# The closing MLP's interpolation moves from the tokens into its weights

## The diff under test

The product with an interpolated input is split: `W*(x + m*(before - x))` becomes `((1-m)*W)*x + (m*W)*before`, with m a factor for each input feature. ScalarE makes both scaled copies of Wfk and Wfr once (`init_mix`, eight operations on 128 x 256; the scale 1-m comes from one small VectorE operation). `before` is the same buffer `xe`, read one column earlier. Each key step has 8 matmuls in place of 4. The gate, whose stationary operand are the tokens, takes one sequence of 64 tokens at a time, since the shifted view is not one stretch across sequences: 16 matmuls on 64 columns of the array in place of 4 on 128, alternating between the two halves of the output's partitions. The VectorE steps for the difference and the two inputs go away in all groups. `wkv_sum` takes four slices at a time in groups 0 to 2, and the slices are stored in the order 0, 2, 1, 3, 4, 6, 5, 7 so that four of them lie in four different sets of 32 partitions. The order of all engines' lists is new; the steps are otherwise the same.

```diff
+IN_FOURS = GROUPS - 1
-J_AT = [0, 2, 4, 6, 1, 3, 5, 7]
+J_AT = [0, 2, 1, 3, 4, 6, 5, 7]
...
+        def both(name, i, n, a, b):
+            before = [(w_before(name, k, a, b), seqs(xe[:, i], n)[:, k, :, 0:SEQ]) for k in range(HALF)]
+            now = [(w(name, k, a, b), seqs(xe[:, i], n)[:, k, :, 1:]) for k in range(HALF)]
+            return [pair for k in range(HALF) for pair in (now[k], before[k])]
...
             def wkv_sum(q, n):
-                until(s_prod, S2 * n + SET * (q + 1))
+                many = RJ if n < IN_FOURS else SET
+                until(s_prod, S2 * n + many * (q + 1))
...
-                for k in range(SET):
-                    j = SET * q + k
+                for k in range(many):
+                    j = many * q + k
...
             def ffn_key(_, n):
-                until(s_key_in, n + 1)
-                features_out(claim("ffn_key", n), "Wfk", 0, feat(xk, n), cols_=width(n)).then_inc(s_fk_mm, 1)
...
+                for m in range(HALF):
+                    pairs = both("Wfk", 1, n, m * P, (m + 1) * P)
+                    for k, (weight, src) in enumerate(pairs):
+                        last = mm(ps[:, m], weight, src, k == 0, k == len(pairs) - 1)
...
             def ffn_key_last(_, n):
-                for k in range(HALF):
-                    until(s_key_in, n + 1 + k)
+                for k in range(2 * HALF):
+                    if k % 2 == 0:
+                        until(s_l1_h[1], n + 1 + k // 2)
                     for m in range(HALF):
-                        last = mm(ps[m][:, 0:width(n)], w("Wfk", k, m * P, (m + 1) * P), xk[:, k, cols(n)], k == 0, k == HALF - 1)
+                        weight, src = both("Wfk", 1, n, m * P, (m + 1) * P)[k]
+                        last = mm(ps[m], weight, src, k == 0, k == 2 * HALF - 1)
...
             def ffn_gate(_, n):
-                until(s_gate_in, n + 1)
-                tokens_out(claim("ffn_gate", n), "Wfr", feat(xr, n), cols_=width(n)).then_inc(s_fr_mm, 1)
...
+                pairs = both("Wfr", 1, n, 0, E)
+                for t in range(TT):
+                    for k, (weight, src) in enumerate(pairs):
+                        for b in range(2):
+                            last = mm(ps[b * SEQ:(b + 1) * SEQ, t, :], src[:, 2 * t + b, :], weight, k == 0, k == len(pairs) - 1,
+                                      skip_group_check=True)
...
+            def init_mix(_, n):
+                act.wait_ge(s_init_keys, 1)
+                for name, (mix, _, cols_) in SHIFTED.items():
+                    act.wait_ge(s_w_loaded[3 if name == "maa_w1" else 5], 16)
+                    for k in range(HALF):
+                        A(w_before(name, k, 0, cols_), w(name, k, 0, cols_), ACT.Copy, scale=vec(mix, k))
+                    for k in range(HALF):
+                        at = V_AT[mix] - V_AT["maa_x"] + k
+                        last = A(w(name, k, 0, cols_), w(name, k, 0, cols_), ACT.Copy, scale=keep[:, at:at + 1])
+                    last.then_inc(s_w_mixed, 1)
...
-            def shift_last(h, n):
...
-            def lerp_key_last(h, n):
...
-            def lerp_key(_, n):
...
-            def lerp_gate(_, n):
```

More of the change, by code:

```diff
@@ L73 @@
 ROW = 16
-J_AT = [0, 2, 4, 6, 1, 3, 5, 7]
+J_AT = [0, 2, 1, 3, 4, 6, 5, 7]
+SHIFTED, SHIFTED_COLS = {}, 0
+for _name, _mix, _n in [("Wfk", "mix_k", E), ("Wfr", "mix_r", E)]:
+    SHIFTED[_name] = (_mix, SHIFTED_COLS, _n)
+    SHIFTED_COLS += HALF * _n
 C_IDENT, C_PAR, C_HEADS, C_ONES, C_SEL = 0, P, P + 2, P + 2 + JJ * 32, 2 * P + 2 + JJ * 32
@@ L85 @@
     "pe": """
[L86 to L115, removed]
@@ L141 @@
-    kvr_out.0.3 kvr_out.1.3 state_in.3.3 ffn_square.0.2 decay_exp.0.3 ffn_tanh.0.2 kvr_out.2.3 gate_tanh.0.3 square.0.3
-    fold.0.3 normed.4.3 ffn_relu.0.3 ffn_relu.1.3 ffn_tanh.0.3""",
+    warm.0.0:0 warm.1.0:1 warm.2.0:0 warm.3.0:1 norm_turn.0.0:0 warm.4.0:1 key.0.0:2 query.0.0:1 norm_turn.0.1:0
+    scores.0.0:2345 scores_rest.0.0 key.0.1:0 value.0.0:3 query.0.1:4 probs_turn.0.0:3 probs_turn.1.0:5 weigh.0.0:34
+    weigh.1.0 probs_turn.2.0:5 probs_turn.3.0:0 weigh.2.0 weigh.3.0 scores.0.1:0521 scores_rest.0.1 attended_turn.0.0:4
@@ new lines @@
+    attention_out.0.0:0 key.1.0:2 value.0.1:1 value.1.0:0 norm_turn.1.0:2 query.1.0:4 probs_turn.0.1:2 probs_turn.1.1:1
+    scores.1.0:5367 scores_rest.1.0 probs_turn.2.1:1 weigh.0.1:24 probs_turn.3.1:5 weigh.1.1 weigh.2.1 weigh.3.1 key.1.1:7
+    probs_turn.4.0:2 attended_turn.0.1:4 weigh.4.0:20 attention_out.0.1:5 probs_turn.5.0:4 probs_turn.6.0:6 probs_turn.7.0:3
+    weigh.5.0 weigh.6.0 weigh.7.0 attended_turn.1.0:2 norm_turn.1.1:0 attention_out.1.0:3 query.1.1:0 value.1.1:3
+    norm_turn.2.0:0 scores.1.1:7264 scores_rest.1.1 mlp_up.0.0:0 mlp_up.1.0:2 mlp_up.2.0:3 mlp_up.3.0:2 mlp_down.0.0:4
@@ new lines @@
+    mlp_down.1.0 mlp_down.2.0 mlp_down.3.0 probs_turn.4.1:2 norm_turn.0.2:3 probs_turn.5.1:6 probs_turn.6.1:4 weigh.4.1:20
+    weigh.5.1 weigh.6.1 probs_turn.7.1:4 norm_turn.3.0:6 weigh.7.1 query.0.2:4 lora_in.0.0:6 attended_turn.1.1:0
+    mix.0.0:2375 attention_out.1.1:0 kvr.0.0:3 decay_in.0.0:0 kvr.1.0:3 decay_out.0.0:05 spread.0.0:37 kvr.2.0:0
+    norm_turn.2.1:7 key.0.2:3 mlp_up.0.1:7 mlp_up.1.1:4 value.0.2:0 mlp_up.2.1:7 bonus.0.0:3 scores.0.2:5261 scores_rest.0.2
+    mlp_down.0.1:4 mlp_down.1.1 wkv_sum.0.0:0 mlp_up.3.1:7 wkv_sum.1.0 gate_in.0.0:5 heads_turn.0.0:2 mlp_down.2.1 key.1.2:7
@@ new lines @@
+    probs_turn.0.2:6 mlp_down.3.1 probs_turn.1.2:6 weigh.0.2:03 y_turn.0.0:2 value.1.2:6 wkv_out.0.0:4 probs_turn.2.2:2
+    probs_turn.3.2:5 weigh.1.2 weigh.2.2 weigh.3.2 norm_turn.3.1:5 attended_turn.0.2:0 norm_turn.4.0:5 attention_out.0.2:3
+    lora_in.0.1:0 mix.0.1:3724 ffn_key.0.0:5 norm_turn.1.2:4 kvr.0.1:2 query.1.2:4 decay_in.0.1:2 scores.1.2:7630
+    scores_rest.1.2 decay_out.0.1:24 spread.0.1:71 kvr.1.1:6 ffn_gate.0.0:3 kvr.2.1:5 probs_turn.4.2:2 probs_turn.5.2:4
+    norm_turn.0.3:3 ffn_value.0.0:7 probs_turn.6.2:1 probs_turn.7.2:3 weigh.4.2:42 weigh.5.2 weigh.6.2 weigh.7.2 key.0.3:5
@@ new lines @@
+    attended_turn.1.2:2 query.0.3:4 attention_out.1.2:2 bonus.0.1:5 scores.0.3:4316 scores_rest.0.3 gate_in.0.1:2
+    value.0.3:4 norm_turn.2.2:5 wkv_sum.0.1:3 mlp_up.0.2:0 mlp_up.1.2:1 mlp_up.2.2:5 mlp_down.0.2:1 mlp_up.3.2:5 wkv_sum.1.1
+    mlp_down.1.2 heads_turn.0.1:6 mlp_down.2.2 probs_turn.0.3:3 probs_turn.1.3:5 mlp_down.3.2 probs_turn.2.3:5
+    probs_turn.3.3:2 weigh.0.3:34 weigh.1.3 weigh.2.3 weigh.3.3 y_turn.0.1:6 key.1.3:2 norm_turn.3.2:6 attended_turn.0.3:4
+    wkv_out.0.1:3 attention_out.0.3:4 lora_in.0.2:2 value.1.3:3 mix.0.2:2467 norm_turn.1.3:5 norm_turn.4.1:1 query.1.3:2
@@ new lines @@
+    kvr.0.2:3 scores.1.3:2176 scores_rest.1.3 kvr.1.2:3 decay_in.0.2:1 spread.0.2:32 decay_out.0.2:71 kvr.2.2:6
+    probs_turn.4.3:4 ffn_key.0.1:3 probs_turn.5.3:2 probs_turn.6.3:7 probs_turn.7.3:4 weigh.4.3:36 weigh.5.3 weigh.6.3
+    weigh.7.3 bonus.0.2:4 attended_turn.1.3:3 attention_out.1.3:6 gate_in.0.2:3 ffn_gate.0.1:6 norm_turn.2.3:3 wkv_sum.0.2:1
+    mlp_up.0.3:7 ffn_value.0.1:6 mlp_up.1.3:3 mlp_up.2.3:7 wkv_sum.1.2 mlp_down.0.3:4 heads_turn.0.2:7 mlp_down.1.3
+    mlp_up.3.3:6 mlp_down.2.3 y_turn.0.2:7 mlp_down.3.3 wkv_out.0.2:7 warm.5.0:4 warm.6.0:6 norm_turn.3.3:6 warm.7.0:4
@@ new lines @@
+    norm_turn.4.2:4 lora_in.0.3:6 mix.0.3:7132 ffn_key.0.2:4 kvr.0.3:3 kvr.1.3:4 decay_in.0.3:3 spread.0.3:21
+    decay_out.0.3:37 spread.1.3:24 ffn_gate.0.2:1 kvr.2.3:3 spread.2.3:12 spread.3.3:47 gate_in.0.3:3 wkv_sum.0.3:7
+    warm.8.0:4 bonus.0.3:2 wkv_sum.1.3 warm.9.0:4 wkv_sum.2.3 wkv_sum.3.3 warm.10.0:2 heads_turn.0.3:2 wkv_fold.0.3:73
+    ffn_value.0.2:4 y_turn.0.3:1 wkv_out.0.3 warm.11.0:4 warm.12.0:3 norm_turn.4.3:3 ffn_key_last.0.3:47 ffn_gate.0.3:3
+    ffn_value.0.3:74""",
+    "act": """
@@ new lines @@
+    norm.0.0 normed.0.0 norm.0.1 key_out.0.0 query_out.0.0 normed.0.1 key_out.0.1 value_out.0.0 probs_exp.0.0 probs_exp.1.0
+    query_out.0.1 probs_out.0.0 probs_out.1.0 probs_exp.2.0 probs_exp.3.0 probs_out.2.0 probs_out.3.0 attended.0.0
+    key_out.1.0 probs_exp.0.1 norm.1.0 normed.1.0 probs_exp.1.1 value_out.0.1 query_out.1.0 probs_out.0.1 probs_out.1.1
+    probs_exp.2.1 probs_exp.3.1 probs_out.2.1 probs_out.3.1 value_out.1.0 probs_exp.4.0 probs_out.4.0 attended.0.1
+    probs_exp.5.0 probs_exp.6.0 probs_exp.7.0 probs_out.5.0 probs_out.6.0 probs_out.7.0 norm.1.1 attended.1.0 normed.1.1
@@ new lines @@
+    key_out.1.1 query_out.1.1 norm.2.0 normed.2.0 value_out.1.1 gelu.0.0 gelu.1.0 init_exp.0.0 gelu.2.0 gelu.3.0
+    probs_exp.4.1 probs_exp.5.1 probs_exp.6.1 norm.0.2 probs_out.4.1 probs_out.5.1 probs_out.6.1 probs_exp.7.1 normed.0.2
+    probs_out.7.1 normed.3.0 lora_out.0.0 attended.1.1 kvr_out.0.0 state_in.0.0 decay_tanh.0.0 kvr_out.1.0 decay_exp.0.0
+    norm.2.1 state_in.1.0 normed.2.1 kvr_out.2.0 query_out.0.2 gelu.0.1 key_out.0.2 state_in.2.0 init_mix.0.0 gelu.1.1
+    state_in.3.0 gelu.2.1 value_out.0.2 square.0.0 gelu.3.1 gate_tanh.0.0 probs_exp.0.2 probs_exp.1.2 probs_out.0.2
```

(109 more changed lines are left out.)

137 lines of the change are left out of this document (16 added, 121 removed).

## The program it belongs to

```python
x1 = x + og * g @ Wo.T
xc = _ln(x1, ln2_w, ln2_b)
sx2 = concatenate([state[:, 0:1] - xc[:, :1], xc[:, :-1] - xc[:, 1:]], axis=1)
xk2 = xc + sx2 * ffn_maa_k          # per feature
xr2 = xc + sx2 * ffn_maa_r
rr = sigmoid(xr2 @ Wfr.T)
kk = square(relu(xk2 @ Wfk.T))
return x1 + rr * (kk @ Wfv.T)
```

## The kernel as it stood

| | |
|---|---|
| time, median of 3 | 333.1 us |
| profiled execution, its time / its span | 333.29 / 331.2 us |
| TensorE matmul busy | 301.7 us, 91% |
| VectorE busy | 259.3 us, 78% |
| ScalarE, GpSimd busy | 163.5 us, 49%; 105.9 us, 32% |
| mean granted TensorE clock | 0.985 |
| VectorE: `shift`, `lerp_key`, `lerp_gate` and their `_last` forms, closing MLP | 3.4 + 3.8 + 4.7 = 11.9 us in 21 instructions |
| TensorE idle, 100 to 260 us | 5.5 of 160 us |
| VectorE idle, 100 to 260 us | 15.1 of 160 us |

### Profiler output for the unedited kernel

The page is one execution under the profiler, slowest core; times in us unless marked ns, Lnnn a source line. Parts: engine busy times, 40 slices in busy tenths (PEclk is TensorE's granted clock), DMA queues, the critical chain, the costliest instruction groups (busy, mean ns, idle before and its releaser), DMA issues. The chain is left out here.

```text
span 331.2 us, 6349 instructions
## 1 busy us (share of the span) xinstructions
PE 301.7 (91%) x2382; PEld 226.7 (68%) x2382; DVE 259.3 (78%) x539; ACT 163.5 (49%) x344; POOL 105.9 (32%) x112
## 2 busy tenths in 40 slices
PE   7889897999999999889999999999899979959855
PEld 3668686778867868767897779767656845524534
DVE  4094697274667999995999999799998579799674
ACT  2673878358535715744854673366525221610211
POOL 5063863144155123329715210367140010010000
PEclk9999999799999999999999999999999999977999
DMA  7676600010007001002500000007000000000000
GB/s 200 242 288 212 204 22 2 0 35 0 2 34 191 1 2 34 0 1 92 133 2 0 2 1 2 33 33 190 2 0 32 3 0 2 1 0 0 3 32 32
DMA packets 9262, 17.08 MB, mean 52 GB/s; under 512 B 2192, under 2 KB 5520, under 8 KB 8720
## 3 DMA queue, kind: packets, MB, share of 16 engines
q1 hardware_dynamic: 9232, 16.68, 16.2%
HBM read 14.84 MB, written 1.84 MB: 50 GB/s over the span
## 5 line engine op out<-in xcount | busy, mean ns | idle before, releaser
L663 PE MATMUL bank<-hT,W 128*128 128x256 f32 x224 | 52.1, 383 | 2.6 <-ACT hT L1000 2.5
L663 PEld LDWEIGHTS bank<-hT,W 128*128 128x128 f32 x224 | 41.9, 191 | 11.6 <-ACT hT L1000 5.9
L1450 DVE TENSOR_TENSOR_SCAN wkv<-dec,wkv 128x512 f32<-128x512 f32 x32 | 38.5, 1218 | 0.0
L663 PE MATMUL bank<-xm,W 128*128 128x256 f32 (+1 forms) x160 | 36.8, 399 | 0.3 <-POOL xm L1651 0.3
L1634 POOL TENSOR_TENSOR probs<-probs,mask1b 128x512 f32<-128x512 f32 x16 | 22.8, 1446 | 39.1 <-DVE probs L1296 39.1
L663 PEld LDWEIGHTS bank<-xm,W 128*128 128x128 f32 (+1 forms) x160 | 25.9, 181 | 12.1 <-issue 6.5
L1296 DVE TENSOR_TENSOR probs<-bank,mask 128x512 f32<-128x512 f32 x32 | 20.6, 680 | 13.9 <-issue 7.7
L663 PE MATMUL bank<-W,hidden 128*128 128x256 f32 x128 | 29.7, 381 | 0.0
L1608 POOL TENSOR_TENSOR rstd<-var_eps,minus_half 128x2 f32<-128x2 f32 x8 | 5.6, 698 | 73.5 <-DVE var_eps L1270 73.5
L663 PEld LDWEIGHTS bank<-W,hidden 128*128 128x128 f32 x128 | 23.8, 190 | 4.9 <-ACT hidden L1088 1.1
L1301 DVE TENSOR_REDUCE row_max<-probs 128x8 f32<-128x512 f32 x32 | 21.5, 676 | 6.6 <-POOL probs L1634 6.6
(11 more groups left out here) (146 smaller groups left out, 583.9 us busy)
## 6 DMA issues: line engine op xcount, KB each, us to landing
wkv<-v_rows SPq DMA_DIRECT2D x18, 256.0 KB, 4.4
...
```

The lines of the kernel that those rows point to most:

```text
L663: return nc.tensor.matmul(o, lhsT, rhs, start=start, stop=stop, **kw)
L1450: v.tensor_tensor_scan(line, lines(dec, n), line, 0.0, ALU.mult, ALU.add).then_inc(s_scanned, 1)
```

## Timing with the edit

The kernel now needs 2.7% more time.

The changed kernel takes 341.3 us (median of 4 runs, 339.22 to 343.44), the kernel before 332.4 us beside it: a ratio of 1.0267 with a 95% interval of 1.023 to 1.0304, so it is slower by some 9 us. The forecast was 335.5 us with 340 as its upper end.

What follows compares the result with a forecast made beforehand. TensorE was taken as the tighter engine where the change acts. From 333.1 us, +2.2 at the end, -1 in the last recurrence and +1.2 in the middle gave 335.5 us, range 330.5 to 340.

Steps and rivals of the forecast that it cites:

- TensorE is the tighter engine: Where the change acts, TensorE was taken as tighter: from 180 to 200 us busy for 20.00 us, VectorE for 19.12.
- The keys cost +1.7 us a group: Closing MLP's keys: twice the matmul products on TensorE, +1.7 us in each group.
- the gate: Closing MLP's gate: four times the matmuls, each half the columns, pairs overlapping; another +1.7 us a group, +13.7 with the keys.
- The sums shrink by 4 us: Recurrence sums on TensorE, 15.3 us in all, were estimated to shrink by 4 us across three groups.
- TensorE's net of both terms: Whole kernel: added key and gate products less the shrinking sums, about +9.5 us on TensorE.
- The end: Last group's closing MLP: keys start earlier, keys and gate take 3.4 us each, value starts later; +2.2 us.
- The last recurrence: VectorE sets the pace there and loses 2.9 us of interpolations, mostly filling a wait; counted as -1 us.
- The middle: TensorE gets +10.2 us, gives back 4; some 5 us of its idle time and VectorE's relief absorb most; +1.2 us.
- The copies are hidden: The eight ScalarE operations that copy the weights were taken to add no time.
- The strongest way to the other side: VectorE paces the middle and last recurrence, half its 11.9 us comes off: 330 us; faster by over 0.5% had 0.29.

## Looking back

### Why the prediction was wrong

The main cause of the measured outcome: the second product of every weight of the closing MLP, on an engine that had no room for it. In the old order of the steps, with everything else held, the additional matmuls took the kernel from 330.3 to 343.9 us, 13.6 us for 13.7 us of matmul work. The new order, made to hold them, comes to 341.3 us, about 2 less. That has a price: with the second products left out it takes 338.1 us where the old order takes 330.3. So taking the products out of the changed kernel wins only 3.2 us; the 11.0 us between 341.3 and 330.3 belong to the products and the order made for them together. Of the rest of the change, the sums in fours took 1.8 us off, VectorE's relief nothing in the old order, and the copies of the weights cost nothing in the changed kernel (341.7 us without them).

Step by step:

- *TensorE is the tighter engine.* Right: 91% busy against VectorE's 78%, and the added TensorE work cost 13.6 us where the VectorE work taken away gave nothing.
- *The keys cost +1.7 us a group and the gate, its pairs of half-wide matmuls overlapping, another +1.7.* Right: one after another the keys took 3.6 us and the gate 3.6, where each took 1.7 to 1.8. A plain matmul of 256 elements starts every 1.72 / 4 = 0.43 us. The Trainium skill, page "FP8 and Floating Point Precision", section "TensorE Precision Notes", says that true FP32 makes four passes through the array. An estimate from it, with one element a cycle in each pass at 2.4 GHz, is 0.427 us for 256 elements, and the trace agrees. That two matmuls into different column positions run at once is told by the Trainium skill, page "TensorE: Matmul & The Clock Gate", section "Part 3: Packing small matmuls — row/col tiling"; here the eight half-wide matmuls of a gate step without the predecessors took 1.95 us in the timeline and the four full-wide ones 1.89, so the overlap of pairs was complete.
- *The sums shrink by 4 us* (the recurrence's slices, added up on TensorE four at a time in place of two). Their records fell from 15.3 to 11.0 us, right in size. But alone they made the kernel only 1.8 us faster, and the prediction had counted all 4 as time given back. For TensorE's net of both terms it had +9.5 us (13.7 less 4 is 9.7); its busy time grew by 8.3 in the profiles.
- *The end: +2.2 us.* 2.7 in the trace, from the start of the last normalized features to the value matmuls. Right in mechanism and nearly in size.
- *The last recurrence: -1 us from VectorE's relief.* Wrong. In the traces the stretch from the third group's head norm to the last group's product with Wo became longer, 55.8 us from 54.3. And in the old order all of the relief was worth nothing: with 11.9 us of interpolation gone the kernel took 330.3 us against 329.8. (In the new order the kernel with the interpolations on VectorE took 346.9 us and the one without them and without the second products 338.1. At one of the places where they stood TensorE idled for 4.47 us, so the 8.8 us are at least in part the price of their places. The changed kernel has no interpolations there.)
- *The middle: TensorE gets +10.2 and gives back 4, and 5 us of its idle time and VectorE's relief absorb most, so +1.2.* This is the step that failed and carries the miss. The idle time didn't absorb: from 100 to 260 us TensorE was busy for 152.6 us before the products were added and 153.1 after, so the waits stayed and the work came on top of them, 7.3 us until the last group's features; the longest wait, ahead of a sum of the last recurrence, was 3.68 us without the products and 3.58 with them, 7 us later. In an order of fixed lists those waits hang on other engines' results that come later too when TensorE is later. The new order did lay the products where TensorE waits (148.96 us busy of these 160 without them, 152.92 with them), but in this order the waits are there at a price: it reaches the third head norm at 263.2 us without the products and at 263.6 with them, some 4 us later than the kernel before, of which 1.5 to 1.8 were there at the first head norm. The prediction counted the room as free.
- *The copies are hidden.* Right for the changed kernel. It was not self-evident: in the old order, placed ahead of an eviction that frees a bank, the same copies made TensorE wait 2.50 us.
- Not in the prediction at all: in the profiled execution of the changed kernel the product with Wo ahead of the last norm ran for 3.67 us instead of 1.99, at a granted clock of 0.50 from 321 to 324 us. TensorE had waited 1.75 us before the transposes ahead of it, 0.89 in the kernel before; without the second products it waited 1.75 us as well and the product took 1.99, so the cause of the lower clock is not shown. Up to 1.8 us more of that execution were there at the first head norm, probably from a late transfer, told at the end.

Ahead of the end the loss so came out at some 6 us (8.9 in all less 2.7) where the prediction had 0.2 (1.2 less 1), and in the 6 us the 2 that the new order gave back are already counted.

The strongest way to the other side named in the prediction (VectorE paces the kernel and half of its 11.9 us comes off) is refuted by the run of 330.3 us: with all of the 11.9 us gone nothing came off the 329.8.
